# A state-space layer's convolution moved into its input projection, its gate moved to GpSimd, a last product turned round

### What is the reference?

```python
# layer 1 (state space), per sequence: 256 channels, 16 states, 4 taps
xr = layernorm(x) @ W_in.T
x_ssm, res = xr[..., :256], xr[..., 256:]
x_conv = silu(causal_depthwise_conv(x_ssm, conv_w) + conv_b)     # out[t] = sum_k w[k] * x_ssm[t-3+k]
delta  = softplus(x_conv)
A_d    = exp(delta[..., None] * -exp(A_log))
h[t]   = A_d[t] * h[t-1] + x_conv[t]**2                          # 16 states for each channel
y      = x_conv * sum(h, states) * silu(res) + D * x_conv
x = x + y @ W_out.T
# layer 2: gated experts; layer 3: attention with 16 heads
# layer 4 (feed-forward), per sequence
u = layernorm(x)
h = silu(u @ w1.T * s1) * (u @ w2.T * s2)
h = gelu(h @ h1.T * sh1)
h = gelu(h @ h2.T * sh2)
x = x + (h @ w3.T) * s3
```

### Which lines change?

In layer 1 each channel tile's input weights are multiplied, once at the start, by the four taps of the convolution; the head then makes four products with the input shifted by 0 to 3 positions, accumulated in the bank, and one VectorE operation adds the bias and clips. The raw gate gets a buffer of its own, and its product with the sigmoid moves from VectorE, with the bank as operand, to GpSimd, from SBUF. In layer 4 the last product has the weights stand and the activations stream, 512 columns at a time; ScalarE scales the result, TensorE transposes it back in four parts, and VectorE adds the residual. The table of planned times is another one throughout (`PERIOD` from 78858 to 70626, `F_PERIOD` from 24000 to 24942, in ns).

```diff
 def pe_s_head(self, b):
...
-            pe.matmul(bank[:], w[:, ct * P:(ct + 1) * P], xnt[:], start=True, stop=True).then_inc(self.t_s_in.sem)
+            for back in range(TAPS):
+                ins = pe.matmul(bank[:, back:], self.taps[:, ct, back], xnt[:, 0:SEQ - back], start=(back == 0),
+                                stop=(back == TAPS - 1))
+            ins.then_inc(self.t_s_in.sem)
...
 def act_s_head(self, b):
-            act.activation(tmp, bank[:], ACT.Identity, bias=self.conv_b[:, ct:ct + 1],
-                           scale=self.conv_w[:, ct, TAPS - 1:TAPS]).then_inc(self.a_s_tap.sem)
-            act.activation(xc, xc, ACT.Exp, scale=-1.0).then_inc(self.a_s_sig.sem)
+            act.activation(xc, tmp, ACT.Exp, scale=-1.0).then_inc(self.a_s_sig.sem)
...
-            act.activation(gate, gate, ACT.Exp, scale=-1.0).then_inc(self.a_s_sig2.sem)
+            act.activation(gate, raw, ACT.Exp, scale=-1.0).then_inc(self.a_s_sig2.sem)
...
 def dve_s_head(self, b):
-            dve.wait_ge(self.a_s_tap.sem, self.a_s_tap.at(b, ct))
-            for back in range(1, TAPS):
-                if back > 1:
-                    dve.wait_ge(self.v_s_conv.sem, self.v_s_conv.at(b, 4 * ct + back - 2))
-                dve.scalar_tensor_tensor(
-                    out=tmp[:, back:], in0=bank[:, 0:SEQ - back], scalar=self.conv_w[:, ct, TAPS - 1 - back:TAPS - back],
-                    in1=tmp[:, back:], op0=ALU.mult, op1=ALU.add).then_inc(self.v_s_conv.sem)
-            dve.tensor_scalar(xc, tmp, -40.0, None, ALU.max).then_inc(self.v_s_conv.sem)
+            dve.tensor_scalar(tmp, bank[:], self.conv_b[:, ct:ct + 1], -40.0, ALU.add, ALU.max).then_inc(self.v_s_conv.sem)
             dve.wait_ge(self.t_s_res.sem, self.t_s_res.at(b, ct))
-            dve.tensor_scalar(gate, bank[:], -40.0, None, ALU.max).then_inc(self.v_s_clip.sem)
-            dve.wait_ge(self.a_s_sig2.sem, self.a_s_sig2.at(b, 3 * ct + 2))
-            dve.tensor_tensor(gate, bank[:], gate, ALU.mult).then_inc(self.v_s_gate.sem)
+            dve.tensor_scalar(raw, bank[:], -40.0, None, ALU.max).then_inc(self.v_s_clip.sem)
...
 def pool_s_head(self, b):
+            pool.wait_ge(self.a_s_sig2.sem, self.a_s_sig2.at(b, 3 * ct + 2))
+            pool.tensor_tensor(gate, raw, gate, ALU.mult).then_inc(self.p_s_gate.sem)
...
 def dve_setup(self, general):
+        for ct in range(CT):
+            dve.tensor_tensor(self.taps[:, ct], self.w_in[:, ct * P:(ct + 1) * P].unsqueeze(1).to_broadcast([P, TAPS, P]),
+                              self.states[ct - CT][:].rearrange("p (a b) -> p a b", a=TAPS), ALU.mult).then_inc(self.v_taps.sem)
...
 def pe_f_out(self, b, general):
-        for k in range(NT):
-            for mt in range(MT):
-                for i in range(parts):
-                    ins = pe.matmul(banks[6][:, k * P:(k + 1) * P], self.f_h2[s][mt][:, i, k * P:(k + 1) * P],
-                                    w["w3_t"][:, mt * DM:(mt + 1) * DM], start=(mt + i == 0), stop=(mt == MT - 1 and i == parts - 1))
-        ins.then_inc(self.t_f_out.sem)
+        for mt in range(MT):
+            for i in range(parts):
+                ins = pe.matmul(banks[6][:], w["w3_t"][:, mt * DM:(mt + 1) * DM], self.f_h2[s][mt][:, i],
+                                start=(mt + i == 0), stop=(mt == MT - 1 and i == parts - 1))
+        ins.then_inc(self.t_f_out.sem)
+        yield
+        pe.wait_ge(self.a_f_out.sem, self.a_f_out.at(b))
+        for k in range(NT):
+            ins = pe.transpose(banks[6][:, k * P:(k + 1) * P], self.f_y[:, k * P:(k + 1) * P], self.ident[:])
+        ins.then_inc(self.t_f_back.sem)
...
+    def act_f_out(self, b):
+        act.wait_ge(self.t_f_out.sem, self.t_f_out.at(b))
+        act.activation(self.f_y[:], self.banks[6][:], ACT.Identity, scale=self.s3[:, 0:1]).then_inc(self.a_f_out.sem)
...
 def dve_f_out(self, b):
-        dve.tensor_tensor(out[:], banks[6][:].rearrange("p (k f) -> p k f", k=NT),
-                          self.s3_row[:].unsqueeze(1).to_broadcast([P, NT, DM]), ALU.mult).then_inc(self.v_f_out.sem)
-        dve.tensor_tensor(out[:], out[:], self.x(b), ALU.add).then_inc(self.v_f_out.sem)
+        dve.tensor_tensor(out[:], banks[6][:].rearrange("p (k f) -> p k f", k=NT), self.x(b), ALU.add).then_inc(self.v_f_out.sem)
```

More of the change, by code:

```diff
@@ L47 @@
 STATE_BUFFERS = 10
-PERIOD, F_PERIOD = 78858, 24000
+PERIOD, F_PERIOD = 70626, 24942
 TIMES = {
[L53 to L144, removed]
@@ new lines @@
+    "sp_loads": [121228],
+    "sp_rows": [214940, 226374, 254521, 263574, 279920, 280552],
+    "sp_weights": [161359],
+    "pe_setup": [-137933],
+    "pe_s_out": [82165],
+    "pe_scores": [203918, 207841, 210559, 215173, 219067, 222005, 225608, 227530, 232761, 237437, 239394, 242949,
+        246216, 249040, 252178, 254939, 258148, 260542, 264762, 266445],
+    "pe_bound": [238588],
+    "dve_setup": [-79805, -45367, -40636, -31179, -23966, -14247, -10943, -7900],
+    "dve_scans": [-1678, 1556, 4015, 6681, 9572, 11711, 15471, 17890, 22047, 23581, 25295, 27342, 28944, 30620,
+        30828, 31966, 35690, 38018, 39723, 41750, 44785, 47243, 48585, 50637, 53212, 54288, 54704, 55104, 57673,
+        58640, 60943, 60946],
@@ new lines @@
+    "dve_s_out": [48039, 77514, 83811],
+    "dve_f_moments": [292035],
+    "dve_bound": [239446],
+    "act_setup": [-270080, -267003],
+    "act_decays": [-4926, -1772, -1123, -234, 910, 3147, 4166, 4309, 5119, 5836, 7508, 9417, 11007, 11993, 14758,
+        19446, 22198, 25547, 25732, 28599, 32737, 37302, 37866, 40030, 40640, 41704, 43805, 45691, 47154, 48791,
+        52298, 53579],
+    "act_inputs": [-5352, 33386],
+    "act_f_rstd": [307777],
+    "pool_setup": [-35649],
+    "pool_sums": [5217, 8209, 8993, 11113, 15432, 17582, 20728, 23817, 27912, 28771, 30755, 31968, 33837, 35421,
+        37306, 39432, 42957, 42963, 45825, 47575, 49543, 51792, 52736, 53994, 57338, 59611, 61752, 65425, 66119,
+        68035, 70509, 73794],
@@ new lines @@
+    "pool_t_proj": [190421],
+    "pool_masks": [208929, 217079, 218767, 227699, 237606, 240589, 247176, 252950, 255909, 262171, 270533, 271640],
+    "sp_f": [309895],
+    "pe_f_flags": [131944],
+    "dve_f_setup": [-4007],
+    "dve_f_compare": [6614, 44499, 65808, 85662, 133514, 262523],
+    "dve_f_flags": [118829, 196838],
+    "dve_clips": [210199, 220130, 221449, 227353, 235874, 239219, 246651, 253627, 256662, 261440, 267137, 272820],
+    "pe_s_turn": [-56852],
+    "pe_s_head": [-46959, -16578, -3283, 4907],
@@ new lines @@
+    "act_s_head": [-17947, -11303, -1988, 9809, 16167, 19915],
+    "dve_s_norm": [-145419],
+    "dve_s_head": [-36336, -9058, -108, 8814],
+    "pool_s_head": [-12541, -7658, 3038, 12097, 20343, 23029],
+    "pe_values": [214831, 221267, 223745, 226170, 230208, 239052, 242001, 244732, 247329, 253584, 255054, 260149,
+        264184, 270515, 272881, 274550],
+    "pe_t_out": [280180, 282025],
+    "dve_values": [228174, 246652, 262956, 278758],
+    "dve_t_out": [285584],
+    "act_scores": [206122, 210452, 213627, 216385, 219243, 223168, 227685, 231557, 236953, 238765, 241225, 245238,
+        247074, 250348, 252748, 256880, 260157, 263337, 265488, 270539],
@@ new lines @@
+    "act_nums": [225639, 243310, 257114, 274089, 281963],
+    "pe_f_turn": [211],
+    "pe_f_a": [25282, 28956, 36953, 39884],
+    "pe_f_h1": [51210, 57446, 62584, 67158],
+    "pe_f_h2": [87141, 88084, 92093, 98074],
+    "pe_f_out": [120397, 125914],
+    "act_f_turned": [6894],
+    "act_f_a": [26460, 26589, 28156, 34176, 35350, 40669, 43363, 47697],
+    "act_f_h1": [53878, 60344, 66151, 70704],
+    "act_f_h2": [85441, 90486, 93291, 104297],
+    "dve_f_norm": [-10860, 2411],
+    "dve_f_a": [20033, 23713, 30717, 40552],
@@ new lines @@
+    "dve_f_h1": [50283, 55752, 69033, 69889],
+    "dve_f_h2": [85303, 87183, 97740, 102867],
+    "dve_f_out": [130010],
+    "pool_f_a": [26172, 30002, 36630, 43301],
+    "pool_f_h1": [60478, 71228],
+    "pool_f_h2": [96573, 106621],
+    "pe_g_turn": [96208],
+    "pe_g_residuals": [101434, 102963, 105342, 108127, 110190, 112755, 115470, 118212],
+    "pe_g_own": [142787, 145387],
+    "pe_g_experts": [146939, 148473, 150644, 153109, 155724, 158763, 161779, 163861],
+    "act_g_rstd": [91287],
@@ new lines @@
+    "act_g_turned": [98203],
+    "act_g_squares": [103966, 104820, 108250, 109836, 111303, 112415, 117903, 120798],
+    "act_g_gate": [130304, 137533, 143775, 145901],
+    "act_s_rstd": [-124952],
+    "act_s_turned": [-53411],
+    "act_s_xn": [-83925],
+    "act_g_xn": [94003],
+    "act_t_xn": [173524],
+    "dve_g_norm": [85544],
+    "dve_g_sums": [105309, 107425, 110283, 113118, 114814, 116135, 120189, 125886],
+    "dve_g_gate": [130875, 134410, 138828],
+    "dve_g_experts": [149505, 152505, 154995, 156728, 158053, 158930, 160963, 164343, 165249],
@@ new lines @@
+    "pe_t_turn": [175163],
+    "pe_t_proj": [178956, 184470, 188913, 194861, 198829, 206504],
+    "act_t_rstd": [170041],
+    "act_t_turned": [175158],
```

(115 more changed lines are left out.)

24 lines of the change are left out of this document (12 added, 12 removed).

### What does the profiler show before the change?

The page is one execution under the profiler, slowest core; times in us unless marked ns, Lnnn a source line. Parts: engine busy times, 40 slices in busy tenths (PEclk is TensorE's granted clock), DMA queues, the critical chain, the costliest instruction groups (busy, mean ns, idle before and its releaser), DMA issues. The chain is left out here.

```text
span 1781.5 us, 24641 instructions
## 1 busy us (share of the span) xinstructions
PE 1502.4 (84%) x8039; PEld 807.3 (45%) x8039; DVE 1519.0 (85%) x2837; ACT 1284.4 (72%) x2176; POOL 1103.6 (62%) x987
## 2 busy tenths in 40 slices
PE   4245788888889888888888888888898799999997
PEld 1122343333334333333433334333434588888886
DVE  6899999999999999999999999997331688988883
ACT  5665888988989898898989889895555454444441
POOL 5884776868577686867768586775122255555552
PEclk9996999999999999999999999999999699999998
DMA  4000000000000000000000000000200000000000
...
DMA packets 14543, 27.41 MB, mean 15 GB/s; under 512 B 3837, under 2 KB 4550, under 8 KB 13898
## 3 DMA queue, kind: packets, MB, share of 16 engines
...
## 5 line engine op out<-in xcount | busy, mean ns | idle before, releaser
L616 POOL TENSOR_TENSOR sum_fast<-sum_fast,state_fast 128x512 f32<-128x512 f32 x448 | 573.9, 1281 | 78.1 <-DVE state_fast L598 38.0
L598 DVE TENSOR_TENSOR_SCAN state_fast<-state_fast,bank 128x512 f32<-128x512 f32 x512 | 602.7, 1202 | 0.7 <-ACT bank L567 0.7
L1008 ACT ACTIVATE prob_fast<-bank 128x1024 f32<-128x1024 f32 x320 | 326.0, 1020 | 122.1 <-PE bank L992 111.7
L992 PE MATMUL bank<-stacks_fast 64*128 64x512 f32 (+3 forms) x2048 | 361.4, 462 | 50.0 <-ACT prob_fast L1008 46.6
L583 ACT ACTIVATE state_fast<-chan_all_kept,neg_a_fast 128x512 f32<-128x512 f32 x512 | 340.1, 713 | 10.6 <-POOL sum_fast L616 8.5
L1052 POOL TENSOR_SCALAR_AFFINE_SELECT prob_fast<-prob_fast 128x512 f32<-128x512 f32 x256 | 159.9, 636 | 293.6 <-ACT prob_fast L1008 292.1
L992 PEld LDWEIGHTS bank<-stacks_fast 64*128 64x128 f32 x2048 | 170.7, 185 | 250.0 <-ACT prob_fast L1008 150.8
L1069 PE MATMUL bank<-prob_fast,v_ext_fast 128*32 128x512 f32 (+3 forms) x2048 | 177.7, 442 | 8.1 <-POOL prob_fast L1052 7.5
L670 PE MATMUL bank<-resid_m_fast,xnt_g_fast 128*128 128x512 f32 x256 | 137.2, 637 | 34.5 <-DVE gate_fast L751 33.1
L701 PE MATMUL bank<-we_t_fast,xnt_g_fast 128*128 128x512 f32 x256 | 133.7, 633 | 2.5 <-DVE own_fast L822 2.5
L1545 ACT ACTIVATE full_fast<-bank,sh_kept 128x512 f32<-128x512 f32 x64 | 44.1, 689 | 122.4 <-PE bank L1455 122.4
...
## 6 DMA issues: line engine op xcount, KB each, us to landing
stacks_fast<-parts_fast SPq DMA_DIRECT2D x128, 64.0 KB
stacks_fast<-rest_fast SPq DMA_DIRECT2D x128, 32.0 KB
...
```

Of the source, the lines that this page charges most:

```text
L598: dve.tensor_tensor_scan(h[:], h[:], self.banks[0][:], 0.0, ALU.mult, ALU.add).then_inc(self.v_scan.sem)
L616: pool.tensor_tensor(total[:], total[:], h[:], ALU.add).then_inc(self.p_sum.sem)
L992: ins = pe.matmul(self.scores(b, step)[:, c:c + SEQ - P * kt], rows[:, 1, h // 2, P * kt:P * kt + P], rows[:, 0, h // 2, P * kt:SEQ], star ...
L1008: act.activation(self.probs[u % 2][:, i * 1024:(i + 1) * 1024], self.scores(b, 5 * g + n)[:], ACT.Exp, scale=SCALE).then_inc(self.a_prob.sem)
```

### What were the times without the change?

| what | value |
|---|---|
| time, median of 3 runs | 1786.47 us (1783.78 to 1786.57) |
| profiled execution: its own time, its span | 1786.55 us, 1781.5 us |
| busy share of the span: PE, DVE, ACT, POOL | 84%, 85%, 72%, 62% |
| steady part of phase one, 250 to 1180 us: PE, DVE, ACT, POOL busy | 808.84, 889.74, 822.84, 675.77 us of 930 |
| its scans (32 to a sequence) | 382 |
| steady part of phase two, 1450 to 1550 us: PE, DVE, ACT, POOL busy | 100.00, 90.26, 45.25, 51.98 us of 100 |
| granted TensorE clock in these two parts | 1.00, 1.00 |

### Did it help?

Change in run time: -5.1%.

| | before | after |
|---|---|---|
| median of the runs | 1785.12 us (1783.61 to 1786.57, 4 runs) | 1694.41 us (1693.36 to 1694.72, 4 runs) |
| ratio | 1 | 0.9491 (95% interval 0.9474 to 0.9507) |
| profiled execution: its own time, its span | 1786.55, 1781.5 us | 1694.72, 1693.1 us |

A forecast was written before the change was run, and what follows sets the result against it. VectorE was taken to bound phase one before the change and TensorE after it; TensorE also bounds phase two. 1786 - 99 (phase one) - 19 (phase two) + 4 (setup) = 1672 us, between 1640 and 1715.

The forecast's parts named there:

- VectorE sets phase one's pace, and the change takes 6.1 us for a sequence from it: Phase one: VectorE, busy 889.74 of 930 us, loses 6.1 us for a sequence and falls from 74.5 to 68.4.
- TensorE gains six products at 25.7/48 = 0.54 us, 3.2 us for a sequence: Phase one, convolution: six more TensorE products of 512 columns, 0.54 us each, add 3.2 us for a sequence.
- TensorE rises to 71.0 us: Phase one: TensorE's work for a sequence goes from 67.8 to 71.0 us, making it the longest engine.
- The period is 71.7, since TensorE can run almost without a gap: Phase one: 71.7 us for a sequence, between 71 with TensorE gapless and 71.8 with VectorE's idle time kept.
- 6.2 us for each of 16 sequences, 99 us: Phase one: the period falls from 77.9 to 71.7 us, saving 6.2 us over 16 sequences, 99 us.
- Phase two gives 19 us, since TensorE has no idle time there: Phase two, last product: 3.7 us becomes 2.0 plus 0.5 for transposes, 1.2 less for each of 16 sequences, 19 us.
- Setup gives back 4 us: Start of the kernel: setup for the tap weights costs some 4 us.
- The way to the other side: Phase one: shifted products cost 0.62 us or more, VectorE waits, period stays near 78; about 1795 us; chance of slower 0.03.

### Why was the prediction right, and where it was off?

The forecast was 1672 us, in a range of 1640 to 1715, and the kernel took 1694.41 us against 1785.12. The main cause of the gain is work taken off VectorE, which had set phase one's pace: it went from 74.7 to 69.6 us for a sequence, and the period from 77.8 to 73.5 us, where TensorE, now carrying the convolution, stops it. The other part is the shorter last product: phase two went from 389.3 to 365.7 us. With the convolution alone put back on ScalarE and VectorE the kernel took 1733.84 us, 39.4 more; with the last feed-forward product put back 1717.23, 22.8 more; with the gate's product put back on VectorE 1698.02, 3.6 more. These add up to 66 us; with all three put back at once it took 1798.90, 104 us more. So the parts are not independent: in the kernel after, TensorE's limit hides what the gate saves VectorE. With the gate alone put back, VectorE's work rose by 1.0 us for a sequence and the period stayed at 73.5; with all three put back, its work was 2.5 us above that with the convolution alone put back (74.8 and 72.3) and the period 3.5 us above (79.1 and 75.6). That this makes up all of the 38 us between 66 and 104 is not shown: the granted TensorE clock in 250 to 1000 us was also lower with all three put back, 0.96 against 1.00 in the kernel after, and no run took the two apart.

- *VectorE sets phase one's pace, and the change takes 6.1 us for a sequence from it.* Right in mechanism; the size is 5.1. The operation that adds the bias and clips takes 0.72 us where 0.67 was assumed, which is 0.1 us of the difference for a sequence; the rest is spread over other operations.
- *TensorE gains six products at 25.7/48 = 0.54 us, 3.2 us for a sequence.* This step failed. The count of 48 was of records, and a product makes two: 24 products took the 25.7 us. In the timeline a tile's eight records take 3.59 us as one piece:

```profile
453.11 3.59 PE L485 MATMUL bank<-xnt_s_fast,taps_fast 128*128 128x512 f32 x8
```

  At a duration of 0.592 us each, the spacing is (3.59 - 0.592)/7 = 0.43 us, so a product is 0.86. With two products more for each tile, four for a sequence, TensorE's work rose by 3.4 us, 0.84 each; with three fewer for each tile, six for a sequence, it fell by 4.6, 0.77 each. The Trainium skill's page "FP8 and Floating Point Precision" (section TensorE Precision Notes) says that true FP32 takes four passes through the array; an estimate from that is 4 x 512/2.4 GHz = 0.853 us for a product, and the trace's 0.86 agrees. The Trainium skill's page "Perfetto Trace Analysis" (note at the top) calls matmul busy time a bad metric of how close a kernel is to roofline, because matmuls are pipelined; the trace agrees in so far as the one product of a tile was busy for 25.7/24 = 1.07 us before, while a product in a chain of four costs 0.86.
- *TensorE rises to 71.0 us.* It rose to 71.5, nearer than the price of a product deserved, which was luck: the six products cost 1.4 us more than assumed, and the rest of its work fell by 0.8 us, as the run with one product for each tile shows (66.9 us for as many products as took 67.7 before).
- *The period is 71.7, since TensorE can run almost without a gap.* This step failed too, and it costs most of the miss. TensorE stays at 97.4%, idle for 1.9 us of each sequence, mostly while it waits for attention's operands, and at 97.5% with two products more for each tile. The period is 73.5.
- *6.2 us for each of 16 sequences, 99 us.* The stages of the two traces give another sum. It was 25 us for the first three sequences (19 by the forecast), 50 for the next twelve (74), and 9 lost behind the start of the last one (6 to be gained): 66 in all. That last stretch goes with the planned times more than with the operations: it took 235.0 us before and 243.6 after, 238.2 with the new operations in the old planned times and 245.2 with the old operations in the new ones.
- *Phase two gives 19 us, since TensorE has no idle time there.* It gave 23.6, and this step held. The steady sequence of phase two went from 22.67 to 21.41 us, 1.26 for each where 1.2 was forecast, or 20 in all. It took 21.4 us with the new product in the old planned times too, and 22.67 with the old product in the new times, so the order has no part in it. The other 3 us lie at the start and the end of the phase. Putting the product back cost 22.8 us.
- *Setup gives back 4 us.* The first sequence's square starts 1.8 us later, which shows little: in the runs with the same setup it starts between 22.9 and 31.4 us.
- *The way to the other side was that a product costs a full 0.62 us or more and VectorE waits for it.* The first half came true, the second did not: VectorE stayed busy for 94.8% of the period.
- *What the prediction left out* is the table of planned times. It took for granted that an order keeps the longest engine fed. With the new operations in the planned times of the kernel before, the kernel took 1863.93 us: a period of 85.1 us with TensorE at 87% and VectorE at 82%. With the old operations in the new times it took 1798.90. So in phase one neither the operations nor the order gained alone, each fitted by hand into the other's times: it ended at 1488.2 and 1406.6 us, against 1392.2 before and 1327.4 after. The operations free the time, and an order that suits them is needed to have it. Phase two gained 15 us by the new product even in the old times (374.1 against 389.3). How much a better order than the new one could give was not tried.

VectorE's limit is close behind TensorE's. With one product for each tile the period fell to 72.3 us only, and in every run in which VectorE sets it, its share is 95 to 96%; a further gain in phase one must take work from both.
